# dt*x in a selective-scan kernel: x read from copies in PSUM, two small copies moved to ScalarE, and per-tile waits for the conv1d silus

## The chip, the cores and the metric

The kernel runs on one core of a Trainium2 chip. The metric is the device time of one execution in microseconds, taken as the median of several runs. A profile is a separate, traced execution of the same program; it has a time of its own.

## The reference, cut to what matters

The model has two layers on an input of 16 x 96 x 64 x 64. The change lies in the first: a group norm, an input projection, a 3x3 depthwise convolution, a Mamba block over 4096 positions with 192 inner channels and 16 states per channel, gating and an output projection. The second layer (a Fourier-domain mixer and a quantised feed-forward) is not touched. Of the Mamba block the following matters:

```python
xm = silu(conv1d(xm) + c1_b)               # depthwise, 3 taps along the sequence
dt = softplus(dt_r @ dt_w.T + dt_b)
for each position:
    da = exp(dt[..., None] * A)
    h  = da * h + (dt * x)[..., None] * B   # x is xm; 16 states per channel
    y  = sum over states of h * C
y = (y + xm * Dp) * silu(z)
```

## The kernel before, in words

The scan stage (`scan_stage`) takes about 6,350 of the 8,955 us. Its work is cut into 64 runs: a run is 512 positions of two images. The two images' 384 channels lie in three tiles of 128 partitions (n = 0, 1, 2). Each run has 24 steps; a step s covers 16 channels with their states, as two 128x512 halves, and tile s // 8. Every engine executes the same sequence of runs and steps (`body(r, ...)`), each in its own written order, and semaphores tie them together; nothing is planned at run time. While run r is scanned, the same body also prepares run r+1 (`pre`: projections, conv1d, dt, z and gate), finishes run r-1 (`post`) and makes the 3x3 convolution of run r+2 (`conv`).

What each engine does in a step:

- **SP** issues the DMAs: dt of a tile goes to HBM and comes back spread over the states (`dtb`), and so does dt*x (`dx_rows`, `dxb`).
- **ScalarE (ACT)** makes the decays `da` (L611; for every fourth step, s % 4 == 3, into the PSUM tile `ps_x` instead), keeps the last state of a step (L601), and does the activations of the preparation. A silu needs another table than exp, so an `ACT_TABLE_LOAD` stands before a group of silus and one after it (L727).
- **TensorE (PE)** spreads dt*x over the states by a selection matmul into `ps_x` (not for every fourth step), sums h*C over the states into `ps_y`, and does the projections and the convolution (all recorded as L416). From s = 14 on it makes 36 convolution products.
- **VectorE (DVE)** multiplies `ps_x` by B (L759), runs two scans a step (L767), and between steps does the rest: dt*x (L793) for tile 0 at s = 17, for tile 1 at s = 22 (both of the next run) and for tile 2 at s = 1 (of the current one); y + x*D (L776) at s = 11, 19 and 3; the gating (L782) at s = 6 and 7; a small piece of softplus (L787). At s = 0 it copies a run's norm coefficients (L739, 96x12) and its keep flag (L744, 128x1).
- **GpSimd (POOL)** multiplies h by C (`p`, 128x1024 a step), multiplies `dxb` by B for every fourth step, finishes dt (three operations a tile, the last named d0, d1, d2), and multiplies y by silu(z) (`zs`): tile 0 at s = 11, tile 1 at s = 2 and tile 2 at s = 3 of the next body. All its operations are recorded as L803.

In L793 both inputs, `dt_` and `xs`, are in SBUF:

```python
nc.vector.tensor_tensor(dtx[:, tile, :], dt_[:, tile, :], xs[:, pv, tile, :],
                        ALU.mult).then_inc(DX.sem, 1)
```

PSUM has eight banks: four for `ps_x` (two steps), two for `ps_y`, two (`bank_a`, `bank_b`) for everything else. The two banks of `ps_y` alternate between the sums of y of successive tiles and are lent to conv1d, the output projection and two gates in between.

At s = 5 ScalarE waits until the `zs` products of all three tiles of the previous run are done (`yz_ready`), because the silus of conv1d overwrite `xs`; then it does three silus (L616). At s = 6 PE needs the third one before the projection `mo` (`zs,wmo`). At s = 8 to 10 PE and ScalarE take turns on dt (L685, L687): step 10's z projection waits for `re1`, the last of six activations, though one of its two banks is free after `re2`, the fourth. At s = 12 PE needs ScalarE's silu of z (`zs0`) before it goes on with tile 2 of z.

Of the kernel before, what the change touches and what calls it, by code (L numbers as in the profile page):

```python
# [155 lines left out]
def by_pool(s):  # L156

    return s % 4 == 3
# [7 lines left out]
def scan_stage(nc, xn, coef, w, dt_rows, dx_rows, bc_rows, delta):  # L166
# [6 lines left out]
    with ExitStack() as ctx:  # L173
# [3 lines left out]
        def sem(name):  # L177
            return ctx.enter_context(nc.semaphore(name))
# [100 lines left out]
        h_ready = sem("h_ready")  # L279
        hst_kept = sem("hst_kept")  # L280
        coef_picked = sem("coef_picked")
        x_normed = sem("x_normed")
        y_out = sem("y_out")
        p_ready = sem("p_ready")
        yz_ready = sem("yz_ready")
        T = range(3)
# [2 lines left out]
                                   "ex ln zs0 zs1 gs0 zs2 gs1 gs2")  # L289
        PC = Steps(sem("pe_conv"), "cv0 cv1 cv2")  # L290
        AX = Steps(sem("act_conv"), "xa0 xa1 xa2")
        DV = Steps(sem("dve_pre"), "keep m")
        DX = Steps(sem("dve_dtx"), "x0 x1 x2")
        PO = Steps(sem("pool_pre"), "e0 e1 l0 d0 e2 l1 d1 l2 d2")
        PEQ = Steps(sem("pe_post"), "mo0 mo1 mo2 op0 op1")
        DVQ = Steps(sem("dve_post"), "yg0 yg1 yg2")
# [20 lines left out]
        with nc.Block() as block:  # L317
# [96 lines left out]
            def _(pe):  # L414
# [54 lines left out]
                def body(r, par, t, k, conv, pre, S, post):  # L469
                    i1, q, nx = r + 1, r - 1, 1 - par  # L470
                    for s in range(UN):
# [13 lines left out]
                        if s % 2 == 1 and ((S and s >= 5) or (post and s < 5)):  # L485

                            late = s < 5
                            rr, pv, sv = (r - 1, 1 - par, s + UN - 5) if late else (r, par, s - 5)
                            tile, quad = sv // 8, sv % 8 // 2
                            if quad == 0:  # L490

                                wait(pe, y_out, rr * 3 + (tile - 1))
                                if tile == 1 and post:

                                    wait_step(pe, ACQ, q, "ot1")
                                if tile == 1 and pre:

                                    wait_step(pe, AC, i1, "gs0")
                                if tile == 2 and pre:

                                    wait_step(pe, AC, i1, "gs2")
                            wait(pe, p_ready, U - 3)
                            for g in range(4):
                                ins = mm(ps_y[32 * g:32 * g + 32, (3 * pv + tile) % 2, :], ysel[:, quad, :],
                                         p[:, (sv + g // 2) % NPR, g % 2, :], quad == 0, quad == 3)
                            ins.then_inc(y_summed, 1)
# [44 lines left out]
                        if pre:  # L551
                            if s == 8:
                                wait_step(pe, AC, i1, "xp")
                                mm(bank_a, dtw[32:64, 0, :], xp[32:64, :], True, True).then_inc(PE.sem, 1)
                            if s == 9:
                                wait_step(pe, AC, i1, "re0")
                                mm(bank_a[0:64], dtw[32:64, 1, 0:64], xp[32:64, :], True, True)
                                mm(bank_a[64:128], dtw[96:128, 1, 0:64], xp[96:128, :], True, True).then_inc(PE.sem, 1)
                                if post:
                                    wait_step(pe, ACQ, q, "ot1")  # L560
                                mm(bank_b, dtw[96:128, 0, :], xp[96:128, :], True, True).then_inc(PE.sem, 1)
                            if s == 10:
                                wait_step(pe, AC, i1, "re1")
                                mix01((bank_b, bank_a), wm[:, 1], xa, PE).then_inc(PE.sem, 1)
                            if s == 11:
                                if post:
                                    wait_step(pe, ACQ, q, "ot1")
                                gate(ps_y[:, nx, :], nx, 0).then_inc(PE.sem, 1)
                            if s == 12:
                                wait_step(pe, AC, i1, "zs0")  # L570
                                mix2(bank_b, wm[:, 1], xa).then_inc(PE.sem, 1)
                                wait_step(pe, AC, i1, "zs1")
                                gate(bank_a, nx, 1).then_inc(PE.sem, 1)
                            if s == 13:
                                if S:

                                    pe.wait_ge(y_out, r * 3 + 1)
                                gate(ps_y[:, par, :], nx, 2).then_inc(PE.sem, 1)
# [16 lines left out]
            def _(act):  # L595
# [8 lines left out]
                def decay(i, sv):  # L604
# [7 lines left out]
                                                   scale=a_neg[:, 2 * sv + j:2 * sv + j + 1])  # L612
                    ins.then_inc(da_ready, 1)

                def silu(out, in_, bias=0.0):
                    return nc.scalar.activation(out, in_, ACT.Silu, bias=bias)  # L616

                def body(r, par, t, k, conv, pre, S, post):
                    i1, q, nx = r + 1, r - 1, 1 - par
                    for s in range(UN):  # L620
                        U = r * UN + s
                        if S and by_pool(s):
                            decay(r, s)
                        if S and s + 1 < UN and not by_pool(s + 1):
# [3 lines left out]
                        if S:  # L628
                            wait(act, h_ready, U - 2)
                            if s >= 3:  # L630
                                keep_states(s - 3, par)
                            elif not (isinstance(r, int) and r == 0):
                                keep_states(UN + s - 3, 1 - par)
                        if pre:
                            if s == 0:
                                wait_step(act, PC, i1, "cv2")

                                wait_step(act, PE, i1 - 1, "z2")
                                silu(xa[:, 1, :], bank_a).then_inc(AX.sem, 1)
                                silu(xa[:, 2, :], bank_b).then_inc(AX.sem, 1)  # L640
                            if s in (1, 2):
                                if s == 1:
                                    wait_step(act, DV, i1, "keep")
                                    wait_step(act, PO, i1 - 1, "e2")
                                    wait_step(act, PE, i1 - 1, "c2")
                                    nc.scalar.mul(xh[:, :, 0:2], xh[:, :, TC:TC + 2], keepcol[:, nx, :])\
                                      .then_inc(AC.sem, 1)
                                    wait_step(act, AC, i1, "hist")
                                for n in ((0, 1), (2,))[s - 1]:
                                    wait_step(act, PE, i1, f"xm{n}")  # L650
                                    nc.scalar.activation(xh[:, n, 2:TC + 2], (bank_a, bank_b, bank_a)[n], ACT.Copy)\  # L651
                                      .then_inc(AC.sem, 1)
                            if s == 5:
                                if post:

                                    act.wait_ge(yz_ready, r * 3)
                                for n in T:
                                    wait_step(act, PE, i1, f"c{n}")
                                    silu(xs[:, nx, n, :], (bank_b, bank_a, ps_y[:, nx, :])[n], cols[:, n, 3:4])\
                                        .then_inc(AC.sem, 1)  # L660
# [65 lines left out]
                        if (pre and (s in (0, 5) or s in ZG_AT)) or (conv and s in XA_AT):  # L726
                            nc.scalar.preload_act_table_set("natural_log_exp_and_others")  # L727

                all_runs(act, body)

            @block.vector
            def _(dve):
                def body(r, par, t, k, conv, pre, S, post):
                    i1, q, nx = r + 1, r - 1, 1 - par
                    for s in range(UN):
                        U = r * UN + s
                        if conv and s == 0:
                            wait(dve, x_normed, r + 2)
                            nc.vector.tensor_copy(coefcol[:, :, :, :].rearrange("c b p j -> c (b p j)"), coef_v[:, t, k, :])\  # L739
                              .then_inc(coef_picked, 1)  # L740
                        if pre and s == 0:

                            at = keep_v[:, i1 // 2, i1 % 2, :] if isinstance(i1, int) else keep_v[:, t - 1 + k, 1 - k, :]
                            nc.vector.tensor_copy(keepcol[:, nx, :], at).then_inc(DV.sem, 1)  # L744
                        if S:
                            tile = s // 8
                            if s == 0:
# [36 lines left out]
                        if pre:  # L784
                            if s == 10:
                                wait_step(dve, AC, i1, "ex")
                                nc.vector.tensor_scalar(xh[:, :, 0:TC], ab[:, :, :], 1.0, 1.0, ALU.add, ALU.subtract)\  # L787
                                  .then_inc(DV.sem, 1)
                        for tile, at, mine, i, pv in ((0, 17, pre, i1, nx), (1, 22, pre, i1, nx), (2, 1, S, r, par)):
                            if s == at and mine:  # L790
                                wait_step(dve, PO, i, f"d{tile}")
                                wait(dve, dx_stored[tile], i * 16)
                                nc.vector.tensor_tensor(dtx[:, tile, :], dt_[:, tile, :], xs[:, pv, tile, :],  # L793
                                                        ALU.mult).then_inc(DX.sem, 1)

                coef_v = coef[:, :, :, :, :, :].rearrange("c g (t k) b p j -> c (g t) k (b p j)", k=2)
                keep_v = keep[:, :].rearrange("p (t k o) -> p t k o", k=2, o=1)
                all_runs(dve, body)

            @block.gpsimd  # L800
# [1012 lines left out]
```

## Time and profile before

| | us |
|---|---|
| median of 3 runs | 8868.44 (8842.34 to 8871.01) |
| profiled execution, its own time | 8956.86 |
| span of the profile (first to last instruction) | 8955.2 |
| PE busy | 7957.6 (89%) |
| VectorE busy | 7635.9 (85%) |
| GpSimd busy | 6429.9 (72%) |
| ScalarE busy | 5655.0 (63%) |

The profile names an instruction by its source line, engine and operation, and its operands as out<-in. "Idle before, releaser" is the time for which the engine stood still before an instruction, and the instruction that ended the wait. PEclk is the granted clock of TensorE as a share of 2.4 GHz: 0.50 is 1.2 GHz. A matmul's end is modelled, so PE's work is better read from the starts. "x2" in a timeline merges two instructions that follow each other.

### The profile page before, as it was taken

What the parts mean: (1) busy time and instruction counts of PE and PEld (TensorE: products, weight loads), DVE (VectorE), ACT (ScalarE), POOL (GpSimd) and SP (SyncE); (2) the same over time, 40 slices, a digit from 0 to 9 for tenths busy, and PEclk for the clock granted to TensorE, in tenths of its full rate; (3) what the DMA queues carried; (4) which work ended last, traced back from release to release, by engine and by line L of the source; (5) the groups of instructions that cost most, each with busy time, mean ns of one, the idle gap of its engine ahead of it and who ended that gap; (6) DMA issues with size and microseconds to landing.
All of it is one profiled execution on the core that took longest, in us unless ns stands there. A gap on an engine that the chain in (4) does not pass through costs nothing. (4 is left out here: it accounts for less than half of the span.)

```text
span 8955.2 us, 124037 instructions
## 1 busy us (share of the span) xinstructions
PE 7957.6 (89%) x31268; PEld 2783.8 (31%) x31268; DVE 7635.9 (85%) x9322; ACT 5655.0 (63%) x9816; POOL 6429.9 (72%) x3744
## 2 busy tenths in 40 slices
PE   2989999999999999999999999999869979978888
PEld 1222222222222222222222222222225545544444
DVE  4899999999999999999999999999967657768778
ACT  1667667666666666666666676666636635546666
POOL 0888888888888888888888888888865523333333
PEclk9999999999999999999999999999869989999999
DMA  5777777777777777777777777777758765555543
GB/s 144 191 196 205 200 192 203 200 190 196 194 197 194 190 196 202 193 186 193 197 194 189 192 201 193 190 192 195 198 138 197 177 184 153 141 142 117 132 112 92
DMA packets 869585, 1609.71 MB, mean 180 GB/s; under 512 B 81873, under 2 KB 247761, under 8 KB 858514
## 3 DMA queue, kind: packets, MB, share of 16 engines
q1 hardware_dynamic: 862738, 1530.18, 67.8%
q10 hardware_dynamic: 4608, 50.33, 1.3%
q0 software_dynamic: 1792, 25.17, 0.7%
q14 instruction: 402, 3.29, 0.1%
q8 instruction: 45, 0.74, 0.0%
HBM read 1345.31 MB, written 260.05 MB: 179 GB/s over the span
## 5 line engine op out<-in xcount | busy, mean ns | idle before, releaser
L803 POOL TENSOR_TENSOR p<-h,c_t 128x1024 f32<-128x1024 f32 x1536 | 3617.5, 2359 | 684.1 <-DVE h L767 683.2
L767 DVE TENSOR_TENSOR_SCAN h<-da,hst,ps_x 128x512 f32<-128x512 f32 x2304 | 2810.9, 1261 | 0.0
L759 DVE TENSOR_TENSOR ps_x<-ps_x,b_t 128x512 f32<-128x512 f32 x2304 | 1478.5, 687 | 413.9 <-PE ps_x L416 413.8
L416 PE MATMUL ps_pp<-xin,taps 96*128 96x512 f32 (+1 forms) x4608 | 1694.1, 607 | 32.0 <-ACT xin L716 32.0
L611 ACT ACTIVATE da<-dtb,a_neg 128x512 f32<-128x512 f32 x2304 | 1526.1, 711 | 110.0 <-DVE h L767 73.8
L416 PE MATMUL ps_x<-dtx,xsel 32*128 32x512 f32 x4608 | 1348.3, 672 | 262.8 <-DVE h L767 262.8
L803 POOL TENSOR_TENSOR dxb<-dxb,b_t 128x512 f32<-128x512 f32 x768 | 1034.8, 1347 | 122.8 <-DMA dxb<-dx_rows 122.5
L611 ACT ACTIVATE ps_x<-dtb,a_neg 128x512 f32<-128x512 f32 x768 | 498.1, 683 | 726.1 <-DVE h L767 726.1
L767 DVE TENSOR_TENSOR_SCAN h<-ps_x,hst,dxb 128x512 f32<-128x512 f32 x768 | 937.6, 1261 | 19.4 <-ACT ps_x L611 16.3
L416 PEld LDWEIGHTS ps_pp<-xin,taps 96*128 96x128 f32 (+1 forms) x4608 | 564.4, 162 | 1129.0 <-issue 1051.3
L416 PE MATMUL ps_y<-p,ysel 128*32 128x512 f32 x6144 | 884.9, 650 | 6.6 <-POOL p L803 6.6
L416 PE MATMUL ps_pp<-xa,wm 128*64 128x512 f32 (+3 forms) x1792 | 755.0, 739 | 145.6 <-ACT dt L687 100.3
L416 PEld LDWEIGHTS ps_x<-dtx,xsel 32*128 32x128 f32 x4608 | 359.7, 191 | 1079.8 <-DVE h L767 594.0
L1285 POOL TENSOR_TENSOR b_u<-b_u,b_coef 128x384 f32<-128x384 f32 x264 | 263.7, 999 | 480.2 <-DVE b_u L1261 480.2
L1429 POOL TENSOR_TENSOR b_out<-b_t,b_o 96x512 f32<-96x512 f32 x128 | 177.0, 1386 | 556.0 <-DVE b_o L1581 390.1
L616 ACT ACT_TABLE_LOAD x320 | 410.6, 1283 | 218.8 <-POOL zs L803 203.6
L601 ACT ACTIVATE hst<-h,keepcol 128x2 f32<-128x2 f32 x1533 | 440.4, 287 | 56.9 <-DVE h L767 54.7
L972 POOL TENSOR_TENSOR b_sum<-b_xt,b_dl 96x512 f32<-96x512 f32 x128 | 285.4, 2230 | 251.3 <-PE b_ps_c L1065 217.1
L651 ACT ACTIVATE xh<-ps_pp 128x512 f32<-128x512 f32 x192 | 107.7, 596 | 530.5 <-PE ps_pp L416 530.5
L793 DVE TENSOR_TENSOR dtx<-dt,xs 128x512 f32<-128x512 f32 x192 | 431.1, 2245 | 7.5 <-POOL dt L803 7.5
L416 PE MATMUL ps_pp<-zs,wmo 128*64 128x512 f32 (+3 forms) x768 | 325.1, 685 | 116.8 <-ACT xs L616 112.9
L803 POOL TENSOR_TENSOR ab<-ab,xh 128x512 f32<-128x512 f32 x192 | 231.6, 1207 | 260.0 <-DVE xh L787 207.1
(160 smaller groups left out, 12365.7 us busy)
## 6 DMA issues: line engine op xcount, KB each, us to landing
dtb<-dt_rows SPq DMA_DIRECT2D x3072, 256.0 KB, 5.1
dxb<-dx_rows SPq DMA_DIRECT2D x768, 256.0 KB, 4.7
dt_rows<-dt SPq DMA_DIRECT2D x192, 256.0 KB, 3.1
dx_rows<-dtx SPq DMA_DIRECT2D x192, 256.0 KB, 5.1
b_xt<-in_x SPq DMA_DIRECT2D x32, 1536.0 KB, 13.3
b_dl<-delta_chunks SPq DMA_DIRECT2D x32, 1536.0 KB, 18.4
spectrum<-b_fa SPq DMA_DIRECT2D x128, 384.0 KB, 6.1
b_at<-spectrum SPq DMA_DIRECT2D x64, 768.0 KB, 8.8
```

Of the source, the lines that this page charges most:

```text
L416: return nc.tensor.matmul(out, lhsT, rhs, start=start, stop=stop)
L601: nc.scalar.mul(hst[:, 2 * sv:2 * sv + 2], h[:, sv % NH, :, TC - 1], keepcol[:, 1 - pv, :])\
L611: ins = nc.scalar.activation(at, dtb[:, sv % NDT, j, :], ACT.Exp, scale=a_neg[:, 2 * sv + j:2 * sv + j + 1])
L616: return nc.scalar.activation(out, in_, ACT.Silu, bias=bias)
L651: nc.scalar.activation(xh[:, n, 2:TC + 2], (bank_a, bank_b, bank_a)[n], ACT.Copy)\
L759: nc.vector.tensor_tensor(bu[:, j, :], bu[:, j, :], b_t[:, par, b, :], ALU.mult)\
L767: ins = nc.vector.tensor_tensor_scan(h[:, s % NH, j, :], decay[:, j, :], bu[:, j, :], hst[:, 2 * s + j:2 * s + j + 1], ALU.mult, ALU.add)
L793: nc.vector.tensor_tensor(dtx[:, tile, :], dt_[:, tile, :], xs[:, pv, tile, :], ALU.mult).then_inc(DX.sem, 1)
L803: return nc.gpsimd.tensor_tensor(out, a, b, op)
L972: nc.gpsimd.tensor_tensor(ts[:, k % 2, :].rearrange("c (a n) -> c a n", a=NJ), tokens, change, ALU.add)\
L1285: nc.gpsimd.tensor_tensor(U[:, m, :], U[:, m, :], c3, ALU.add).then_inc(biased, 1)
L1429: nc.gpsimd.tensor_tensor(of_chunk(ot[:, :], k % NCH), by_n2(t1[:, k % 8, :]), by_n2(o16[:, k % 2, :]), ALU.add).then_inc(finished, 1)
```

## The change

For dt*x, ScalarE first copies the tile of x from SBUF into a bank of `ps_y` that is not in use just then (`copy_x`: tile 0 at s = 16, tile 1 at s = 22, tile 2 at s = 1), and VectorE reads x from there. The new semaphore steps `XC` tell VectorE that a copy is there. PE waits for VectorE's dt*x before it sums y into a bank that held a copy (at tile 0 for x2, at tile 2 for x0); ScalarE waits for y_out before it copies tile 1, and for dt*x of tile 1 before it copies tile 2 into the same bank. The copies of the norm coefficients and of the keep flag go from VectorE to ScalarE, also at s = 0. The silus of conv1d wait each for the `zs` product of their own tile. At step 10 PE does the two banks of the z projection one after the other, the first behind `re2`, the second behind `re1`.

```diff
-        DV = Steps(sem("dve_pre"), "keep m")
+        DV = Steps(sem("dve_pre"), "m")
+        XC = Steps(sem("act_xc"), "xc0 xc1 xc2")
...
                             if quad == 0:
 
                                 wait(pe, y_out, rr * 3 + (tile - 1))
+                                if tile == 0:
+
+                                    wait_step(pe, DX, r, "x2")
+                                if tile == 2 and pre:
+
+                                    wait_step(pe, DX, i1, "x0")
...
                             if s == 10:
+                                wait_step(pe, AC, i1, "re2")
+                                mm(bank_a, wm[:, 1, 0:128], xa[:, 1, :], True, False)
                                 wait_step(pe, AC, i1, "re1")
-                                mix01((bank_b, bank_a), wm[:, 1], xa, PE).then_inc(PE.sem, 1)
+                                mm(bank_b, wm[:, 1, 0:128], xa[:, 0, :], True, False)
+                                mm(bank_b, wm[0:64, 1, 128:256], xa[0:64, 2, :], False, True).then_inc(PE.sem, 1)
+                                mm(bank_a, wm[64:128, 1, 128:256], xa[64:128, 2, :], False, True).then_inc(PE.sem, 1)
...
+                def copy_x(pv, tile, bank):
+
+                    nc.scalar.activation(ps_y[:, bank, :], xs[:, pv, tile, :], ACT.Copy).then_inc(XC.sem, 1)
+
...
+                        if conv and s == 0:
+                            wait(act, x_normed, r + 2)
+                            nc.scalar.activation(coefcol[:, :, :, :].rearrange("c b p j -> c (b p j)"), coef_v[:, t, k, :],
+                                                 ACT.Copy).then_inc(coef_picked, 1)
+                        if pre and s == 0:
+
+                            at = keep_v[:, i1 // 2, i1 % 2, :] if isinstance(i1, int) else keep_v[:, t - 1 + k, 1 - k, :]
+                            nc.scalar.activation(keepcol[:, nx, :], at, ACT.Copy).then_inc(keep_picked, 1)
...
+                        if S and s == 1:
+
+                            wait_step(act, DX, r, "x1")
+                            copy_x(par, 2, par)
...
+                            if s == 16:
+
+                                wait_step(act, AC, i1, "gs2")
+                                copy_x(nx, 0, par)
+                            if s == 22:
+                                if S:
+
+                                    act.wait_ge(y_out, r * 3 + 2)
+                                copy_x(nx, 1, nx)
...
                             if s == 5:
-                                if post:
-
-                                    act.wait_ge(yz_ready, r * 3)
                                 for n in T:
+                                    if post:
+
+                                        act.wait_ge(yz_ready, r * 3 + (n - 2))
                                     wait_step(act, PE, i1, f"c{n}")
...
-                        if conv and s == 0:
-                            wait(dve, x_normed, r + 2)
-                            nc.vector.tensor_copy(coefcol[:, :, :, :].rearrange("c b p j -> c (b p j)"), coef_v[:, t, k, :])\
-                              .then_inc(coef_picked, 1)
-                        if pre and s == 0:
-
-                            at = keep_v[:, i1 // 2, i1 % 2, :] if isinstance(i1, int) else keep_v[:, t - 1 + k, 1 - k, :]
-                            nc.vector.tensor_copy(keepcol[:, nx, :], at).then_inc(DV.sem, 1)
...
-                        for tile, at, mine, i, pv in ((0, 17, pre, i1, nx), (1, 22, pre, i1, nx), (2, 1, S, r, par)):
+                        for tile, at, mine, i, bank in ((0, 17, pre, i1, par), (1, 22, pre, i1, nx), (2, 1, S, r, par)):
                             if s == at and mine:
                                 wait_step(dve, PO, i, f"d{tile}")
+                                wait_step(dve, XC, i, f"xc{tile}")
                                 wait(dve, dx_stored[tile], i * 16)
-                                nc.vector.tensor_tensor(dtx[:, tile, :], dt_[:, tile, :], xs[:, pv, tile, :],
+                                nc.vector.tensor_tensor(dtx[:, tile, :], dt_[:, tile, :], ps_y[:, bank, :],
                                                         ALU.mult).then_inc(DX.sem, 1)
```

## Rows read from the trace of the kernel before

**Rows 1.** Instructions of line 744, one a run: duration min/median/max, first and last start.

```profile
L744 DVE COPY keepcol<-keep x59: 136/139/141, 431.3 to 6210.9; 128x1 f32 x59
```

**Rows 2.** Busy time by engine in windows: two whole runs, then three stretches inside runs.

```profile
core 0: us, PE busy (x) PEld busy (x) DVE busy (x) ACT busy (x) POOL busy (x), PEclk, DMA share, GB/s
3102.26:3200.30 98.04, 89.23 (x354) 24.54 (x352) 91.55 (x97) 69.83 (x119) 86.28 (x49) 0.94 0.75 198
3597.40:3698.70 101.30, 93.33 (x356) 25.84 (x356) 91.88 (x98) 66.95 (x114) 86.26 (x48) 0.90 0.72 193
...
3003.60:3008.00 4.40, 4.39 (x13) 1.21 (x14) 4.40 (x8) 0.30 (x1) 4.37 (x3) 0.50 0.94 268
3142.00:3147.60 5.60, 5.60 (x8) 1.60 (x8) 5.60 (x5) 5.58 (x9) 4.49 (x3) 0.50 0.57 190
3086.00:3101.00 15.00, 14.83 (x68) 3.68 (x64) 14.46 (x15) 5.39 (x9) 15.00 (x9) 1.00 0.82 213
```

**Rows 3.** VectorE by line: busy us, mean ns, idle before; the whole span.

```profile
L793 DVE TENSOR_TENSOR dtx<-dt,xs 128x512 f32<-128x512 f32 x192 | 431.1, 2245 | 7.5 <-POOL dt L803 7.5
...
L739 DVE COPY coefcol<-coef 96x12 f32 x60 | 17.6, 294 | 0.7 <-issue 0.7
```

**Rows 4.** Durations min/median/max in ns of lines 793 (31 of them), 782 and 611.

```profile
L793 DVE TENSOR_TENSOR dtx<-dt,xs x31: 655/1531/5272, 2995.9 to 3992.6; 128x512 f32<-128x512 f32 x31
...
L782 DVE TENSOR_TENSOR gs<-ps_pp,gs x128: 660/691/693, 359.7 to 6599.7; 128x512 f32<-128x512 f32 x128
...
L611 ACT ACTIVATE ps_x<-dtb,a_neg x768: 666/678/716, 247.2 to 6580.2; 128x512 f32<-128x512 f32 x192
```

**Rows 5.** Timeline of VectorE around dt*x: tile 1 held long, tile 1 held short, tile 0.

```profile
2995.93 5.25 DVE L793 TENSOR_TENSOR dtx<-dt,xs 128x512 f32<-128x512 f32 x1
...
3097.18 1.70 DVE L793 TENSOR_TENSOR dtx<-dt,xs 128x512 f32<-128x512 f32 x1
...
3077.68 1.53 DVE L793 TENSOR_TENSOR dtx<-dt,xs 128x512 f32<-128x512 f32 x1
```

**Rows 6.** Timeline of GpSimd: beside the long dt*x, then from step 18 on.

```profile
2994.74 4.67 POOL L803 TENSOR_TENSOR p<-h,c_t 128x1024 f32<-128x1024 f32 x2
2999.37 1.26 POOL L803 TENSOR_TENSOR lg<-lg,ab 128x512 f32<-128x512 f32 x1
...
3082.93 2.35 POOL L803 TENSOR_TENSOR p<-h,c_t 128x1024 f32<-128x1024 f32 x1 [0.26 <-DVE h L767]
...
3095.98 5.11 POOL L803 TENSOR_TENSOR p<-h,c_t 128x1024 f32<-128x1024 f32 x2
...
3109.34 1.87 POOL L803 TENSOR_TENSOR dxb<-dxb,b_t 128x512 f32<-128x512 f32 x1
```

**Rows 7.** Timeline of PE: first matmuls behind both dt*x, then the anchors of the walk.

```profile
3003.61 2.07 PE L416 MATMUL ps_x<-dtx,xsel 32*128 32x512 f32 x4 [4.03 <-DVE h L767]
...
3101.31 1.13 PE L416 MATMUL ps_x<-dtx,xsel 32*128 32x512 f32 x4 [0.48 <-DVE h L767]
...
3055.38 2.08 PE L416 MATMUL ps_pp<-xa,wm 128*64 128x512 f32 x8
...
3077.77 1.13 PE L416 MATMUL ps_x<-dtx,xsel 32*128 32x512 f32 x4
...
3124.20 1.12 PE L416 MATMUL ps_pp<-zs,wmo 128*128 128x512 f32 x2 [0.61 <-ACT xs L616]
...
3141.92 5.79 PE L416 MATMUL ps_pp<-xa,wm 128*128 128x512 f32 x8 [1.57 <-ACT dt L687]
...
3150.90 2.08 PE L416 MATMUL ps_pp<-xa,wm 128*64 128x512 f32 x8
```

**Rows 8.** Timeline of ScalarE: its waits at steps 1 and 5, and the silu of z.

```profile
3106.43 1.09 ACT L651 ACTIVATE xh<-ps_pp 128x512 f32<-128x512 f32 x2 [1.15 <-PE ps_pp L416]
...
3121.01 1.28 ACT L616 ACT_TABLE_LOAD   x1 [5.43 <-POOL zs L803]
...
3148.73 1.08 ACT L616 ACTIVATE zs<-ps_pp 128x512 f32<-128x512 f32 x2
```

More of the change, by code:

```diff
@@ L281, in scan_stage @@
         coef_picked = sem("coef_picked")
+        keep_picked = sem("keep_picked")
         x_normed = sem("x_normed")
@@ L640, in body @@
                                 silu(xa[:, 2, :], bank_b).then_inc(AX.sem, 1)
+                            if s == 16:
[5 more added lines that the diff above has]
+                                copy_x(nx, 1, nx)
                             if s in (1, 2):
                                 if s == 1:
-                                    wait_step(act, DV, i1, "keep")
+                                    act.wait_ge(keep_picked, r + 2)
                                     wait_step(act, PO, i1 - 1, "e2")
@@ L727, in body @@
                             nc.scalar.preload_act_table_set("natural_log_exp_and_others")
+                coef_v = coef[:, :, :, :, :, :].rearrange("c g (t k) b p j -> c (g t) k (b p j)", k=2)
+                keep_v = keep[:, :].rearrange("p (t k o) -> p t k o", k=2, o=1)
                 all_runs(act, body)
@@ L788, in body @@
                                   .then_inc(DV.sem, 1)
-                        for tile, at, mine, i, pv in ((0, 17, pre, i1, nx), (1, 22, pre, i1, nx), (2, 1, S, r, par)):
+                        for tile, at, mine, i, bank in ((0, 17, pre, i1, par), (1, 22, pre, i1, nx), (2, 1, S, r, par)):
                             if s == at and mine:
                                 wait_step(dve, PO, i, f"d{tile}")
+                                wait_step(dve, XC, i, f"xc{tile}")
                                 wait(dve, dx_stored[tile], i * 16)
-                                nc.vector.tensor_tensor(dtx[:, tile, :], dt_[:, tile, :], xs[:, pv, tile, :],
+                                nc.vector.tensor_tensor(dtx[:, tile, :], dt_[:, tile, :], ps_y[:, bank, :],
                                                         ALU.mult).then_inc(DX.sem, 1)
-                coef_v = coef[:, :, :, :, :, :].rearrange("c g (t k) b p j -> c (g t) k (b p j)", k=2)
-                keep_v = keep[:, :].rearrange("p (t k o) -> p t k o", k=2, o=1)
                 all_runs(dve, body)
```

## The prediction

> **What bounds the kernel now.** I read the busy times by run first, then VectorE's lines, then the timelines of four engines around one dt*x, and last I followed one cycle of waits from run to run. The keep-flag copy comes once a run: 59 of them from 431.3 to 6210.9 us, so 58 periods of 99.65 us [rows 1]. The table of windows shows that no engine fills a period: in a run of 98.04 us VectorE works 91.55, PE 89.23, GpSimd 86.28, ScalarE 69.83; in one of 101.30 us PE's clock averages 0.90 [rows 2]. So the bound changes hands inside a run, and the question is who is waited for at each place.
>
> The place that stands out is dt*x of tile 1. VectorE's 192 dt*x take 2245 ns in the mean [rows 3], and 0.66 at the shortest [rows 4]. The timeline shows 5.25 us for one of tile 1, 1.70 for another, 1.53 for one of tile 0 [rows 5]. The long one starts at 2995.93 while GpSimd is in two products (to 2999.41) and then `lg` (to 3000.63), and it ends 0.55 after that [rows 5, 6]: it was held until GpSimd paused, and then ran at its shortest. Behind it PE had stood still for 4.03 us; its next four matmuls took 2.07 us instead of the 1.13 behind a short hold, where PE stood 0.48 [rows 7]. In that stretch the granted clock is 0.50, so 1.2 GHz [rows 2]. The hold is paid twice: once as a stop of both engines, once as PE's slow work behind it.
>
> **dt*x from PSUM.** The nearest form is the gating product, one input from PSUM, the other from SBUF, output to SBUF, same shape: 128 of them lie between 660 and 693 ns with GpSimd busy most of the time [rows 2, 4]. So I put dt*x at 0.69. The bounds: 0.66 (never held) and 2245 ns (the hold comes from something else, nothing gained). VectorE gets back 192 x (2.245 - 0.69) = 299 us.
>
> The Trainium skill (VectorE: DVE Perf Modes, section on the TRN2 errata) speaks against it: a source in PSUM costs VectorE 62 cycles more an instruction than one in SBUF, 65 ns at its 0.96 GHz. By that, an estimate from the page, the 192 would cost 12 us more than unheld ones; the rows put 0.03 us on each, 6 us in all. The Trainium skill (SBUF — State Buffer, section Who interferes with whom) also says that such a collision blocks the later instruction until the earlier one has finished. By that rule tile 1 would wait for one GpSimd instruction, some 3 us in all, and removing it would bring only half; the 5.25 us row reaches over the ends of two.
>
> **The copies.** Three a run. ScalarE's nearest row, exp from SBUF to PSUM, takes 0.68 us [rows 4]: 2.0 us a run. The two small copies leave VectorE (17.6 us for 60 [rows 3], 0.14 each [rows 1]: together 0.43 a run) and cost ScalarE between those prices and 0.68; I take 0.3 each. ScalarE goes from 69.8 to about 72.4 of 98 busy [rows 2]. The copies at steps 16 and 22 fall into its 28 idle us, and it works at least a step ahead of VectorE there (its decays are for the next step), so their readers at steps 17 and 22 don't wait; I cost them at nothing. Without the cover each would cost up to its 0.68 a run. The one of tile 2 is the tight one: it stands at s = 1 behind the wait for dt*x of tile 1, and the history copy and the copies of the projection are queued behind it, for which PE waits at s = 2. There ScalarE still waited 1.15 us for PE [rows 8], which covers 0.68. Without that cover it would cost up to 0.68 a run, 41 us in all. PE's two new waits (x2 before s = 5, x0 before s = 21) are for products that VectorE makes four steps earlier; PE runs at most two ahead, so nothing. SP's stores of dt*x come earlier, no DMA is added or put behind another.
>
> **The silus.** ScalarE waits 5.43 us at s = 5 for GpSimd's last `zs`, loads its table, does three silus, and PE starts `mo` 3.19 us after that last `zs` (3124.20 - 3121.01) [rows 7, 8]. With a wait for each tile, the table and two silus lie before 3121.01, in the 5.43; one silu of about 0.69 is left: 2.5 us a run. Bounds: 0 (PE is late itself) and 2.5. In this run PE had stood only 0.61, but because it is behind after slow work; I take 2.5.
>
> **Step 10.** PE stands 1.57 us for dt and then does the z projection in 5.79 at 0.50 of the clock [rows 2, 7]. Half of it may now start two activations earlier. But PE's next z work cannot start before the first silu of z is out, 3148.73 + half of 1.08 = 3149.3, and starts at 3150.90 [rows 7, 8]. So the gain is 0 to 1.6 us a run, and ScalarE ends it; taken as 0.
>
> **The sum.** I walk one cycle from the z projection of step 12 to the same point one run later, in a cycle whose dt*x of tile 1 was held shortly: 3055.38 to 3150.90 [rows 7], 95.52 us, already 4.13 below the mean of 99.65 [rows 1], for the reason above.
> - To GpSimd's product of step 18 at 3082.93 (27.55 us [rows 6, 7]) PE bounds: dt*x of tile 0 ends at 3079.21 [rows 5], PE's operand for step 18 is out at 3078.90 [rows 7]. Of the 0.84 us that it shortens, some 0.25 count.
> - To the last `zs` at 3121.01 (38.08 us) GpSimd bounds: 15.00 us busy of 15 in the stretch shown [rows 2]. Two of its products took 5.11 against 4.67 unheld, one `dxb` 1.87 against some 1.26 for a product of that size [rows 6]; with dt*x off its reads it gets back 0.44 + 0.61 = 1.05.
> - To `mo` at 3124.20 (3.19): 2.5.
> - To the z projection (26.70): 0.
>
> This gives 95.52 - 3.8 = 91.7 us. PE's clock is the open term: the shorter cycle has other short stops, and a stretch at half clock lost up to 2.9 us here (half of 5.79). I add nearly half, 1.3: 93.0 us. So 6.65 us a run. Three of the 64 lack neighbours on one side: 61 x 6.65 = 406 us. Against the profiled execution's 8956.9 that is 8551. The profiled one lies 88 us above the median of the runs (8868.4); I take half of that off, since part of it should be the long holds that go: **8508 us**.
>
> **Rivals.**
> - *The gain is given back.* VectorE, PE and GpSimd all work 86 to 92 us a run [rows 2], so behind the stop the next engine is nearly full; with new stops of PE of 1 to 2 us, two or three stretches at half clock come back. 96 to 97 us a run: the gain is then 2.7 to 3.7 us a run, and the time 8690 to 8750 by the same steps. For it: slow stretches stand behind stops as short as 1.57 us [rows 7]. Against: the run after a short hold has a clock of 0.94 [rows 2].
> - *Full clock throughout.* No slow stretch on the path and step 10's gain is kept: 90 us, some 180 less than my figure, 8325.
> - *It doesn't do what it says.* dt*x is held even from PSUM (by its SBUF input or its output). Then only the silus count, at most 2.5 x 61 = 150 us: 8720. The gating product's 693 at most speaks against it [rows 4].
> - *Slower.* PE loses its clock at step 12: ScalarE's silu of z stays where it was while PE comes earlier, so PE stops there for 2 to 3 us in each run, and the clock falls for the convolution products behind it, in which nothing but PE counts. Each us there at 1.2 GHz costs half a us. It must hold for over 13 us a run to eat the 6.65; for 20 us it gives 93.0 + 10.0 = 103.0, 3.35 over the mean of before, and 8868 + 61 x 3.35 = 9072. The stretches seen (5.60 us in [rows 2]) are shorter.
>
> **How the numbers follow.** Forecast (91 to 95.5 us a run) 0.67, given back 0.18, full clock 0.07, not what it says 0.04, slower 0.04. The range goes from 8390 (91.1 us) to 8740 (which takes in most of the gain given back, and the silus alone); outside it lie the full clock, the slower case and the tails of the others. Within 0.3% (27 us, about what a measurement of this kernel can tell from no change): 0.02, out of the poor ends of the cases given back and not as said. Faster 0.94, slower 0.04.
>
> **What would show it.** Line 793 at 0.69 in the mean with a maximum under 0.75; no stop of PE of 4 us near step 0; GpSimd's `dxb` back at 1.26; `mo` within 1 us of the last `zs`; 192 copies of some 0.68 on ScalarE with no VectorE wait for them; the keep copies, now on ScalarE, some 93 us apart. It is wrong if VectorE waits for a copy, if ScalarE's wait at s = 1 turns into one of PE, if PE's mean clock in the stage falls below 0.90, or if dt*x stays over 1 us.

## The result and the profile after

The changed kernel takes 8649.5 us (median, 8637.1 to 8670.7) against 8869.7 before: a ratio of 0.9759, interval 0.9730 to 0.9789. That is 220 us less, where 360 were forecast (8868.4 to 8508). The profiled execution took 8654.5 us.

What the change was to do at dt*x, it did. The source view of three lines (count, duration min/median/max in ns, first and last start) shows dt*x, the copies to PSUM and the keep copy, now on ScalarE; each answers to [rows 1, 3, 4]:

```profile
L825 DVE TENSOR_TENSOR dtx<-dt,ps_y x192: 655/660/687, 217.1 to 6247.7; 128x512 f32<-128x512 f32 x192
...
L629 ACT ACTIVATE ps_y<-xs x192: 575/580/602, 216.4 to 6239.7; 128x512 f32<-128x512 f32 x192
...
L645 ACT ACTIVATE keepcol<-keep x59: 185/190/193, 430.1 to 5954.0; 128x1 f32 x59
```

No dt*x is held any more (687 ns at most; 5272 in [rows 4]). The period is 5523.9 / 58 = 95.24 us, 4.41 less than before. But it is a mean over several kinds of run, as the table of windows shows (columns as in [rows 2]: three whole runs, then a stretch inside the first):

```profile
3101.60:3203.00 101.40, 96.69 (x361) 25.80 (x356) 85.92 (x94) 67.15 (x119) 85.53 (x49) 0.88 0.74 193
3203.00:3295.80 92.80, 86.92 (x358) 23.99 (x356) 85.72 (x94) 70.92 (x123) 84.90 (x49) 0.98 0.79 209
3386.30:3477.50 91.20, 85.19 (x356) 23.55 (x354) 85.28 (x94) 70.27 (x124) 84.77 (x48) 1.00 0.81 211
...
3147.80:3168.00 20.20, 20.20 (x44) 4.65 (x44) 12.60 (x14) 15.95 (x28) 12.69 (x8) 0.51 0.79 187
```

With a full clock a run takes 91.20 us. 14 of the 60 runs in the middle take about 101 (a run counted as 48 of VectorE's scans), and in the one shown TensorE works for 20 us at a granted clock of 0.51 (1.2 GHz), from step 12 into the convolution, while VectorE and GpSimd stand still for over a third of the time. The timelines of PE and then of ScalarE show what comes ahead of it (start, duration, idle before and releaser):

```profile
3144.51 1.13 PE L418 MATMUL ps_x<-dtx,xsel 32*128 32x512 f32 x4
3147.80 3.88 PE L418 MATMUL ps_pp<-xa,wm 128*64 128x512 f32 x8 [2.17 <-ACT zs L632]
...
3201.55 1.69 PE L418 MATMUL ps_x<-dtx,xsel 32*128 32x512 f32 x8
...
3205.12 1.12 PE L418 MATMUL ps_pp<-xa,wm 128*128 128x512 f32 x2 [0.89 <-ACT xa L632]
```

```profile
3121.88 0.69 ACT L632 ACTIVATE xs<-ps_y,cols 128x512 f32<-128x512 f32 x1 [3.99 <-PE ps_y L418]
...
3144.35 1.49 ACT L733 ACTIVATE lg<-ab 128x1536 f32<-128x1536 f32 x1
3145.86 1.28 ACT L632 ACT_TABLE_LOAD   x1
3147.15 1.08 ACT L632 ACTIVATE zs<-ps_pp 128x512 f32<-128x512 f32 x2
...
3221.76 0.69 ACT L632 ACTIVATE xs<-ps_y,cols 128x512 f32<-128x512 f32 x1 [1.62 <-POOL zs L833]
```

PE's stop of 4.03 us near step 0 [rows 7] is gone: the selection products of steps 0 and 1 follow each other (3201.55). A stop of 2.17 us now stands at step 12, where PE waits for ScalarE's first silu of z, which itself waits for nothing but its own queue. By the trace this stop stands in all 60 runs; the granted clock behind it is at half for about 20 us in the 14 long runs, for 3 to 7 us in 42 (the run of 92.80 us is one), and not at all in 4. Over 91.20 us the 60 runs lose 240 us in all, 140 of them in the 14 long runs.

### The profile page after: what moved, and what is told of

It is laid out like the page before. It is cut to its first block and busy times, and to the rows that moved or that the text cites. A ratio compares the mean times of both kernels' runs of the same rounds, so it can differ in the third digit from the quotient of the medians.

```text
span 8652.5 us, 124660 instructions
## 1 busy us (share of the span) xinstructions
PE 7880.3 (91%) x31268; PEld 2737.0 (32%) x31268; DVE 7296.7 (84%) x9194; ACT 5779.5 (67%) x10136; POOL 6361.4 (74%) x3744
## 5 line engine op out<-in xcount | busy, mean ns | idle before, releaser
L418 PE MATMUL ps_pp<-xin,taps 96*128 96x512 f32 (+1 forms) x4608 | 1732.8, 616 | 32.8 <-ACT xin L753 32.7
L418 PE MATMUL ps_x<-dtx,xsel 32*128 32x512 f32 x4608 | 1321.1, 666 | 99.4 <-DVE h L798 96.5
L833 POOL TENSOR_TENSOR dxb<-dxb,b_t 128x512 f32<-128x512 f32 x768 | 976.3, 1271 | 112.1 <-DMA dxb<-dx_rows 112.1
L418 PE MATMUL ps_pp<-xa,wm 128*64 128x512 f32 (+3 forms) x1792 | 712.3, 731 | 187.5 <-ACT zs L632 135.9
L1229 ACT ACTIVATE b_q<-b_q 128x384 f32<-128x384 f32 x264 | 138.0, 523 | 371.6 <-DVE b_q L1300 371.6
L418 PEld LDWEIGHTS ps_pp<-xa,wm 128*64 128x64 f32 (+3 forms) x1792 | 155.4, 170 | 690.5 <-issue 263.4
```

Source lines behind the costliest of these rows:

```text
L418: return nc.tensor.matmul(out, lhsT, rhs, start=start, stop=stop)
L833: return nc.gpsimd.tensor_tensor(out, a, b, op)
```

## The experiments

Two theories stood at the start. **The clock:** the split of step 10 (its z projection done in two parts) brings PE earlier to a place where ScalarE ends the wait, the stop moves from step 10 to step 12, right before the stretch in which only PE counts, and the half clock behind it is paid there. **Its rivals:** the slow stretch comes from PE's work itself; and, for the gain, that the silus or the small copies made it and not dt*x.

**Filling the stop.** The gate product of step 11 goes behind step 12's selection products and is repeated, with the same values:

```diff
-                            if s == 11:
+                            if s == 12:
                                 if post:
                                     wait_step(pe, ACQ, q, "ot1")
+                                for _ in range(2):
+                                    gate(ps_y[:, nx, :], nx, 0)
                                 gate(ps_y[:, nx, :], nx, 0).then_inc(PE.sem, 1)
-                            if s == 12:
                                 wait_step(pe, AC, i1, "zs0")
```

> The changed kernel, with PE's stop at step 12 filled: the gate product of step 11 is done behind step 12's selection products instead, three times over (each 1.06 us at full clock, the same values into the same bank), so that PE works through the 2.17 us in which it waited for ScalarE's first silu of z. No wait is taken away, and PE has 2.1 us a run more to do. Theory (the stop sets off PE's half clock, which the stretch behind it pays): the runs of 101 us disappear, most runs take 91 to 92 us, the mean clock in the stage rises from 0.95 to about 0.99, and the time falls from 8650 to about 8430 us. Rival (the clock falls for what PE does elsewhere, or because of the work behind the stop): the long slow stretch stays, and the added work is seen or not: 8650 to 8780 us.

Measured: 8432.9 us, ratio to before 0.9504 (0.9485 to 0.9523). PE's timeline at step 12 in that kernel:

```profile
4043.37 1.13 PE L418 MATMUL ps_x<-dtx,xsel 32*128 32x512 f32 x4
4044.43 2.85 PE L418 MATMUL ps_y<-xin,wgate 96*128 96x512 f32 x6
4047.72 2.08 PE L418 MATMUL ps_pp<-xa,wm 128*64 128x512 f32 x8 [0.44 <-ACT zs L633]
```

The eight products of z take 2.08 us there, 3.88 behind the stop. Its window from 1000 to 5000 us has a clock of 0.99 (0.95 in the changed kernel); the period is 91.8 us and no run takes over 99.5. More work on PE made the kernel 217 us faster. Two more runs test this. One extra product instead of two:

> The changed kernel, with PE's stop at step 12 filled half: the gate product of step 11 stands behind step 12's selection products and is done twice (the stop shrinks from 2.17 to about 1.1 us). Theory (the stop sets off the half clock, and a shorter one does so less often): between the changed kernel (8650) and the full fill (8433), near 8450 to 8520 us, with no run of 101 us. Rival (only a stop filled up keeps the clock): 8600 us or more.

Measured: 8430.5 us, 0.9484 (0.9459 to 0.9509), clock 0.99 in the same window, with a stop of 1.30 us left in each run:

```profile
4044.71 2.08 PE L418 MATMUL ps_pp<-xa,wm 128*64 128x512 f32 x8 [1.30 <-ACT zs L633]
```

Half the fill does as much as the whole, which is better than the theory's own figure. In neither kernel does the trace show half clock behind step 12 in any of the 60 runs, so the short slow stretches are gone with the long ones. And the move alone, with nothing repeated:

> Control for the fills: the changed kernel, with the gate product of step 11 behind step 12's selection products, once, so nothing is added and the stop stays at about 2.2 us. Theory (the order is not what helped): 8650 us, within 40, with runs of 101 us. Rival (the selection products' coming 1 us earlier is what helped): 8430 to 8550 us.

Measured: 8646.3 us, 0.9730 (0.9703 to 0.9757), with 12 runs of over 99.5 us and half clock behind step 12 in 59 of 60: the order does nothing, the work in the stop does it.

**The split of step 10 undone.**

```diff
-                                wait_step(pe, AC, i1, "re2")
-                                mm(bank_a, wm[:, 1, 0:128], xa[:, 1, :], True, False)
                                 wait_step(pe, AC, i1, "re1")
...
+                                mix01((bank_b, bank_a), wm[:, 1], xa, PE).then_inc(PE.sem, 1)
```

> The changed kernel, with the z projection of step 10 behind re1 as a whole again. PE then stops about 1.5 us at step 10 and about 1.2 us at step 12 instead of 0.4 and 2.2. Theory (a single stop of over 2 us in which PE comes from little work sets off the long slow stretch): the runs of 101 us become fewer, and the time falls to 8550 to 8620 us. Rival (what counts is the sum of the stops from step 9 to step 12, which stays the same, or ScalarE ends both): 8650 us, within 30. The prediction had put the edit itself at 0 to 1.6 us a run of gain, by which undoing it gives 8650 to 8750.

Measured: 8468.6 us, 0.9544 (0.9525 to 0.9563): 181 us faster than with the split, more than the theory said. PE at steps 10 and 12 in one run, and at step 12 in the next; then the window of step 10:

```profile
3972.81 4.69 PE L418 MATMUL ps_pp<-xa,wm 128*128 128x512 f32 x8 [1.58 <-ACT dt L720]
...
3980.55 2.08 PE L418 MATMUL ps_pp<-xa,wm 128*64 128x512 f32 x8
...
4072.18 3.66 PE L418 MATMUL ps_pp<-xa,wm 128*64 128x512 f32 x8 [1.31 <-ACT zs L628]
```

```profile
3972.00:3977.00 5.00, 4.19 (x8) 1.36 (x8) 5.00 (x6) 5.00 (x10) 4.26 (x3) 0.66 0.62 182
3977.50:3990.00 12.50, 12.50 (x52) 3.38 (x50) 11.03 (x14) 12.38 (x19) 11.14 (x8) 1.00 1.00 264
```

Where the stop is at step 10, PE's slow work behind it (0.66) fills the time in which PE would wait for ScalarE, step 12 has no stop, and the convolution runs at 1.00. That is so in 47 of the 60 runs; the other 13 have the stop of 1.31 us at step 12. No run takes over 99.5 us.

Both edits together, with one repeated product:

> The changed kernel with the z projection of step 10 whole again (8469 us so far), and PE's stop at step 12 filled with one gate product more (1.06 us at full clock; the stop there was 1.31 us in some runs and none in others). Theory (any stop right before the convolution is paid by the half clock in it): the stretches at half clock from 45 us into a run on disappear, 8420 to 8460 us. Rival (in the runs where PE is slow from step 10 on, the added work lies on the path): 8480 to 8530 us.

Measured: 8491.0 us, 0.9561 (0.9538 to 0.9584). The rival holds: 22 us slower than without the fill, for in most runs PE is slow from step 10 on and has no stop at step 12 to fill. And the split alone in the kernel before:

> The kernel before, with only the split of the z projection at step 10. Theory (PE then stops longer at step 12, right before the convolution, and loses its clock there): slower than before, 8930 to 9080 us, with runs that are slow for some 20 us from 45 us on. Rival (the earlier start is a gain or nothing, and the loss seen so far needs the rest of the change): 8770 to 8880 us.

Measured: 8925.7 us, 1.0064 (1.0033 to 1.0095). The sign is the theory's, the size (49 us) just short of its range. The traces bear out the place only in part. Five of the 60 runs take about 107 us, with 17 to 20 us at half clock behind step 12, where no run of before takes over 101.3 us; but 20 runs in all take over 99.5 us, fewer than the 38 of before. The profiled execution of before (8956.9 us) is itself slower than the one of this kernel (8926.5), so that the loss rests on the medians alone.

**dt*x from SBUF again**, all else as changed:

```diff
...
-                                nc.vector.tensor_tensor(dtx[:, tile, :], dt_[:, tile, :], ps_y[:, bank, :],
+                                nc.vector.tensor_tensor(dtx[:, tile, :], dt_[:, tile, :], xs[:, pv, tile, :],
```

> The changed kernel, with dt*x reading x from SBUF again (the copies to PSUM are still made, and waited for). Theory (the hold by GpSimd is what the PSUM source removes, and it lies on the path): line 825 goes back from 0.66 to about 2.2 us in the mean, PE stops about 4 us near step 0, and the time goes to about 8720 us (before, less the 150 us of the silus). Rival (the hold was off the path behind GpSimd and PE, and the gain came from the silus and from ScalarE's taking the small copies): dt*x lengthens, but the time stays within 8650 to 8680 us.

Measured: 9080.1 us, 1.0218 (1.0172 to 1.0265). The hold is back, and on the path; it costs 431 us here (the runs lie between 8984 and 9132), far more than the theory's 70. More is paid at step 12 as well: the long slow stretch behind it stands in 29 of the 60 runs, where the changed kernel has 14 (mean clock of the window 0.92).

```profile
L825 DVE TENSOR_TENSOR dtx<-dt,xs x192: 665/1536/5285, 220.0 to 6621.3; 128x512 f32<-128x512 f32 x192
```

**The small copies back on VectorE** (the two `activation` of step 0 are `nc.vector.tensor_copy` again). This run's edit does more than its expectation says: it also undoes the split of step 10, by the same lines as above. What it has to be compared with is therefore the kernel without the split (8468.6 us), not the changed one:

> The changed kernel, with the two small copies back on VectorE. In the prediction they give VectorE 0.43 us a run and cost nothing on ScalarE. Theory (neither engine is waited for at step 0): 8650 us, within 30. Rival (ScalarE's copy there stands behind 2.5 us of its own address work at every second run, and PE waits for its silu after it): 8600 us or less.

Measured: 8790.4 us, 0.9900 (0.9876 to 0.9925). Against 8468.6 that is 322 us slower, 5.3 us a run. Neither theory nor rival holds, since both had the return of the copies cost nothing. VectorE's line, then its timeline, GpSimd's and PE's in that kernel:

```profile
L764 DVE COPY coefcol<-coef 96x12 f32 x60 | 345.0, 5751 | 28.8 <-issue 28.7
```

```profile
4236.55 5.53 DVE L764 COPY coefcol<-coef 96x12 f32 x1 [0.76 <-issue]
4241.99 0.14 DVE L769 COPY keepcol<-keep 128x1 f32 x1
...
4237.24 2.35 POOL L829 TENSOR_TENSOR p<-h,c_t 128x1024 f32<-128x1024 f32 x1
4239.56 1.27 POOL L829 TENSOR_TENSOR dt<-dt,lg 128x512 f32<-128x512 f32 x1
4240.79 1.26 POOL L829 TENSOR_TENSOR dxb<-dxb,b_t 128x512 f32<-128x512 f32 x1
4245.86 2.34 POOL L829 TENSOR_TENSOR p<-h,c_t 128x1024 f32<-128x1024 f32 x1 [3.81 <-DVE h L792]
...
4245.74 2.08 PE L418 MATMUL ps_x<-dtx,xsel 32*128 32x512 f32 x4 [4.43 <-DVE h L792]
```

The hold has moved. A copy of 12 columns, 0.29 us in the mean before [rows 3], now waits through three of GpSimd's operations until GpSimd pauses, just as dt*x of tile 1 did; PE stops for 4.43 us and its next four matmuls take 2.08 us, as behind the held dt*x [rows 7]. Before, the held dt*x had let GpSimd run dry, and the copy behind it went through; behind a short hold it waited for the end of one GpSimd operation. The copy behind the long and behind the short dt*x of [rows 5], and GpSimd's operations there, in the kernel before:

```profile
3003.47 0.14 DVE L739 COPY coefcol<-coef 96x12 f32 x1
...
3101.41 0.93 DVE L739 COPY coefcol<-coef 96x12 f32 x1 [0.16 <-issue]
...
3003.63 2.35 POOL L803 TENSOR_TENSOR p<-h,c_t 128x1024 f32<-128x1024 f32 x1 [3.00 <-DVE h L767]
...
3101.05 1.27 POOL L803 TENSOR_TENSOR lg<-lg,ab 128x512 f32<-128x512 f32 x1
```

Two runs put each part alone into the kernel before:

> The kernel before, with dt*x read from copies in PSUM as the only part of the change (the small copies on VectorE, the silus behind the last zs product, the z projection whole). Theory (GpSimd's hold passes on to the next VectorE instruction that it can hold, the 96x12 coefficient copy, which takes 5.75 us in the mean in the run with the copies back on VectorE): that copy takes over 5 us here too, PE still stops over 4 us near step 0, and the time is 8780 to 8880 us, so little of the gain is there. Rival (the prediction's sum, in which dt*x alone is worth 5.4 us a run): about 8540 us.

Measured: 8937.7 us, 1.0046 (1.0030 to 1.0063): no gain at all, a small loss beyond the theory's range. PE's stop near step 0 comes more often than before, for the copy is held in 58 of 60 runs (over 3 us), where dt*x of tile 1 was held as long in 51 of 64. VectorE's lines in it:

```profile
L764 DVE COPY coefcol<-coef 96x12 f32 x60 | 344.8, 5747 | 31.0 <-issue 31.0
L819 DVE TENSOR_TENSOR dtx<-dt,ps_y 128x512 f32<-128x512 f32 x192 | 126.7, 660 | 16.5 <-ACT ps_y L625 16.5
```

> The kernel before, with the two small copies on ScalarE as the only part of the change. Theory (alone they free nothing, since dt*x of tile 1 is still held and they run unheld behind it): 8830 to 8900 us, dt*x still at about 2.2 us in the mean. Rival (the copies cost VectorE or PE more than their 0.14 us median shows, by their place at the start of a run): 8700 to 8800 us.

Measured: 8882.2 us, 0.9989 (0.9972 to 1.0006), dt*x at 2333 ns in the mean: nothing.

**The silus behind the last `zs` again**, once with the split and once without it:

```diff
+                                if post:
+                                    act.wait_ge(yz_ready, r * 3)
                                 for n in T:
-                                    if post:
-                                        act.wait_ge(yz_ready, r * 3 + (n - 2))
```

> The changed kernel, with the three silus of conv1d behind the last zs product again. Theory (the prediction's term of 2.5 us a run): PE starts mo 3.2 us after the last zs, and the time goes to about 8800 us. Rival (the last silu now waits for PE's conv1d in many runs, so PE is late itself and the term is small): 8650 to 8700 us.

Measured: 8679.7 us, 0.9773 (0.9750 to 0.9796): 30 us, so the rival holds.

> The changed kernel with the z projection whole again and the three silus of conv1d behind the last zs product: what the silus are worth where PE's clock hides less. Theory (PE's conv1d of tile 2 ends about as late as the last zs, so the earlier silus save little): 8469 to 8510 us. Rival (2.5 us a run, as the prediction had it): about 8620 us.

Measured: 8569.5 us, 0.9651 (0.9627 to 0.9675): 101 us more than with the earlier silus (8468.6), between theory and rival. This kernel is also the kernel before with dt*x and the small copies alone changed: 3.5% faster, where each of the two alone gives nothing. Against dt*x alone (8937.7) it is some 350 us faster by the ratios. With the small copies on VectorE the earlier silus are worth more, some 130 us by the ratios of those two runs (1.0046 to 0.9900).

So the change is a sum of three, from medians: dt*x and small copies together -307 us (8876.4, the median of the runs of before by then, to 8569.5), silus -101 (to 8468.6), split +181 (to 8649.5).

## Why the prediction was right, and where its size was off

The time lies in the range, in its slow half; the period of 95.24 us lies at the edge of what the prediction called its forecast (91 to 95.5). Two of its steps were wrong, and one of them stayed hidden by luck.

- **dt*x from PSUM.** Right: 0.69 put, 0.66 measured, no stop of 4 us left. The walk gave 91.7 us ahead of its clock term, and clean runs take 91.20, but that nearness is partly luck: the cycle walked contains the z projection of 5.79 us at half clock [rows 2, 7], which a clean run doesn't have, and the silus' term was too large. The Trainium skill's surcharge for a PSUM source (VectorE: DVE Perf Modes, the errata section) isn't seen: 660 ns at the median, against 655 at the shortest from SBUF [rows 4].
- **The small copies.** The step "together 0.43 a run" failed: it priced them by their rows of before, where they stood in the shadow of the held dt*x. Without the hold of dt*x they are held in its place (5.75 us in the mean). Together with dt*x they decide: on VectorE they cost 322 us (5.3 us a run), and without their move dt*x alone brings nothing. The pair gave 307 us, where the terms for dt*x in the sum (4.13 + 0.25 + 1.05 a run, over 61 runs) made 331. That these agree is luck: by the same sum dt*x alone would have given the same, and it was only because the change moved the copies too that the gain came.
- **The silus.** Mis-sized: 2.5 us a run put (152 us), 101 measured without the split, 30 with it. In half of the runs (21 of 42 between 1000 and 5000 us) the last silu waits for PE's conv1d (3.99 us in the row above), not for `zs`: PE is late there, the bound of 0 that the prediction kept only for its range.
- **Step 10.** This is the other step that failed, and the one that made the forecast too low: "the gain is 0 to 1.6 us a run, and ScalarE ends it; taken as 0". That ScalarE ends it was right. What follows from it was left out: PE's earlier work turns into a longer stop before the convolution. It costs 181 us, 2.9 a run. The mechanism was named as the slower rival, with its place and its clock, but at 4% and with a stretch of 20 us in every run; that comes in 14 of 60, and a shorter one in 42.
- **The clock term.** 1.3 us a run put, 4.0 measured (95.24 - 91.20), for the most part by the same cause: with the stop filled half, the 60 runs take 91.7 us in the mean.
- **Profile and median.** Half of their gap of 88 us was taken off. The changed kernel's profiled execution and its median lie 5 us apart, so the gap belonged to the one execution that was read: no other run of the kernel before took over 8927.8 us. Against the profiled execution alone the sum was 103 us too low (8551 and 8654.5), against the median 141.
- **The copy of tile 2.** Behind it PE waits for ScalarE's `xh` for 0.16 us at most between 1000 and 5000 us, so it is covered. The larger stop of PE near step 0 (0.89 us in the row above) is for the silus `xa`, which stand ahead of this copy. In 29 of 60 runs ScalarE stands about 2 us, by the profile for nothing but "issue", before the moved coefficient copy, which the prediction didn't see. The run of 91.20 us has such a stop too (1.46 us), and in the half-filled kernel runs at full clock take 91.2 us with it and without it, so no cost is seen.

## What to carry to other kernels

An instruction that is held by another engine also shields those behind it: before pricing its removal, look which later instruction can be held in its place, and move both. Work brought forward on an engine up to a wait that another engine ends buys only a longer stop; where TensorE is the bound behind it, that stop can be paid again at half clock, as here. Then it can be worth having TensorE do something useless there, or not bringing the work forward: without the split the kernel takes 8468.6 us, and there the useless work lost 22 us. The best version tried, the changed kernel with one gate product repeated at step 12, takes 8430.5 us, 5.2% less than before.

## What the runs showed of the hardware that was not expected

- A VectorE copy of 96x12 was held for 5.53 us over three GpSimd operations that started after it, and ended when GpSimd had nothing more to do. The Trainium skill (SBUF — State Buffer, section Who interferes with whom) says that such a collision blocks until the other instruction has finished; here, and in the 5.25 us of [rows 5], it lasted over several.
- A stop of 2.17 us was followed by 20.20 us at a granted clock of 0.51, through which PE was busy all the time; with a stop of 1.30 us at the same place and otherwise the same kernel (one product repeated) no run had half clock behind it. What decides between a long slow stretch, a short one and none behind the same stop of 2.17 us was not tried.
